# Hybrid model on eight cores: delta rule in 64x64 array tiles, attention denominators without GpSimd sums, score sums by transposes there and back

## The diff under test

In the delta rule, five products of a chunk and the step of the state run as two 64x64 tiles (`quads`) instead of four 32x32 ones (`pairs`); their left operands are written twice as wide, the foreign heads' half masked to zero, on ScalarE and VectorE. The gram product and the read of the states stay in `pairs`. In the second attention GpSimd adds nothing any more: the product with ones runs over both halves of the keys, and waits for the exponentials alone. In the feed-forward layer each half of the score sums is made of 16 accumulating 128x128 transposes, copied by ScalarE, and transposed back by two more; the keys and values are copied from PSUM to SBUF first. Two of the four expert quads are gated on ScalarE instead of VectorE, and the two quads of a half are no longer added on VectorE but in PSUM, by eight transposes. The last layer adds its residual on VectorE, and the output layer transposes it. The strings of ORDER are new throughout, and small masks are made once at the start (`of_four`, `strip_even`, `strip_minus`, `turn_wide`).

```diff
-GATED_ON_DVE = (0, 1, 2, 3)
-SCORES_ON_PE = (0, 1)
-HALVED = ()
+GATED_ON_DVE = (0, 2)
...
-            TKV = wide[:, 8 * SEQ:12 * SEQ].rearrange("p (c n) -> p c n", c=CHUNKS)
-            T_t = wide[:, 12 * SEQ:14 * SEQ].rearrange("p (c i t) -> p c i t", c=CHUNKS, i=2)
-            steps_t = wide[:, 14 * SEQ:16 * SEQ].rearrange("p (c n) -> p c n", c=CHUNKS)
+            T_t = wide[:, 0:4 * SEQ].rearrange("p (c j t) -> p c j t", c=CHUNKS, j=4)
+            steps_t = wide[:, 0:4 * SEQ].rearrange("p (c a n) -> p c a n", c=CHUNKS, a=2)
+            K_wide = wide[:, 8 * SEQ:12 * SEQ].rearrange("p (c a n) -> p c a n", c=CHUNKS, a=2)
+            TK_wide = wide[:, 12 * SEQ:16 * SEQ].rearrange("p (c a n) -> p c a n", c=CHUNKS, a=2)
+            TV_wide = arena[:, 4 * SEQ:8 * SEQ].rearrange("p (c a n) -> p c a n", c=CHUNKS, a=2)
+            TV = VX[:, 1, :].rearrange("p (c n) -> p c n", c=CHUNKS)
...
-                        pe.wait_ge(*after(L + "summed", 2 * m))
+                        pe.wait_ge(*after(L + "exp", 4 * m))
...
-                        for t in range(TT) if where == 2 or causal else (0,):
+                        for t in range(TT):
...
-                                if where == 2 or causal:
-                                    rhs = PR[:, n % RING, t * SEQ:(t + 1) * SEQ - lo]
-                                else:
-                                    rhs = PS[:, n % (RING // 2), :]
+                                rhs = PR[:, n % RING, t * SEQ:(t + 1) * SEQ - lo]
...
-                    for pair in range(HEADS // 2):
-                        yield AT + 2 * pair + 2
-                        e.wait_ge(*after("b_exp", 2 * pair + 2))
-                        if 2 * pair >= RING // 2:
-                            e.wait_ge(*after("b_weighed", (2 * pair - RING // 2) // 4 + 1))
-                        n, s = 2 * pair % RING, 2 * pair % (RING // 2)
-                        e.tensor_tensor(PS[:, s:s + 2, :], PR[:, n:n + 2, 0:SEQ], PR[:, n:n + 2, SEQ:2 * SEQ], ALU.add)\
-                            .then_inc(sem("b_summed"), 1)
...
+                def quads(pe, out, lhs, rhs, **flags):
+                    for at in range(0, P, 2 * STRIP):
+                        four = slice(at, at + 2 * STRIP)
+                        ins = pe.matmul(out[four], lhs[four], rhs[four], skip_group_check=True, **flags)
                     return ins
...
-                    e.tensor_scalar(T_t[:, :, 0, :], inverse_rows.rearrange(blocks, a=CHUNKS), odd_even[:, 0:1], None, ALU.mult)\
-                        .then_inc(sem("s_inverse_even"), 1)
+                    for j in (0, 2):
+                        ins = e.tensor_scalar(T_t[:, :, j, :], inverse_rows.rearrange(blocks, a=CHUNKS), of_four[:, j:j + 1], None, ALU.mult)
+                    ins.then_inc(sem("s_inverse_even"), 1)
...
-                    e.tensor_copy(TKV[:, CHUNKS // 2:, :], t_kv[:, CHUNKS // 2:, :]).then_inc(sem("s_tkv_kept"), 1)
+                    later = slice(CHUNKS // 2, CHUNKS)
+                    for i in range(2):
+                        e.tensor_scalar(TK_wide[:, later, i, :], t_kv[:, later, 0:STRIP], strip_even[:, i:i + 1], None, ALU.mult)
+                    e.tensor_copy(TV[:, later, :], t_kv[:, later, STRIP:]).then_inc(sem("s_tkv_kept"), 1)
                     yield 34
                     e.wait_ge(*after("s_steps"))
-                    e.tensor_tensor(steps_t, turn_ident[:, :].unsqueeze(1).broadcast_to([P, CHUNKS, STRIP]), step_ps, ALU.subtract)\
-                        .then_inc(sem("s_steps_kept"), 1)
+                    for i in range(2):
+                        ins = e.scalar_tensor_tensor(steps_t[:, :, i, :], step_ps, strip_minus[:, i:i + 1],
+                                                     turn_wide[:, i, :].unsqueeze(1).broadcast_to([P, CHUNKS, STRIP]), ALU.mult, ALU.add)
+                    ins.then_inc(sem("s_steps_kept"), 1)
...
-                        ins = pairs(e, t_kv[:, c, :], T_t[:, c], KV[:, c, :], start=True, stop=True)
+                        ins = quads(e, t_kv[:, c, :], T_t[:, c], KV[:, c, :], start=True, stop=True)
...
-                        ins = pairs(e, step_ps[:, c, :], TKV[:, c, 0:STRIP], KV[:, c, 0:STRIP], start=True, stop=True)
+                        ins = quads(e, step_ps[:, c, :], TK_wide[:, c], KV[:, c, 0:STRIP], start=True, stop=True)
...
-                        ins = pairs(e, state_ps[:, c, :], KV[:, c, 0:STRIP], TKV[:, c, STRIP:], start=(c == 0), stop=False)
+                        if c == 0:
+                            e.wait_ge(*after("s_k_wide"))
+                        ins = quads(e, state_ps[:, c, :], K_wide[:, c], TV[:, c, :], start=(c == 0), stop=False)
...
-                        pairs(e, state_ps[:, c, :], steps_t[:, c, :], states[:, c, :], start=False, stop=True).then_inc(sem("s_chunk"), 1)
+                        quads(e, state_ps[:, c, :], steps_t[:, c], states[:, c, :], start=False, stop=True).then_inc(sem("s_chunk"), 1)
                         if c == 1:
                             yield 36.2
                             for k in range(CHUNKS):
-                                pairs(e, q_less[:, k, :], TKV[:, k, 0:STRIP], reads[:, k, :], start=(k == 0), stop=True)
+                                quads(e, q_less[:, k, :], TK_wide[:, k], reads[:, k, :], start=(k == 0), stop=True)
                         if c in (2, 3):
                             yield 37.2
+                            if c == 2:
+                                e.wait_ge(*after("s_tv_wide"))
                             for k in range((c - 2) * 8, (c - 1) * 8):
-                                ins = pairs(e, out_ps[:, k, :], TKV[:, k, STRIP:], reads[:, k, :], start=False, stop=False)
+                                ins = quads(e, out_ps[:, k, :], TV_wide[:, k], reads[:, k, :], start=False, stop=False)
...
+                    yield 5
+                    e.wait_ge(*after("s_kv"))
+                    for i in range(2):
+                        ins = e.activation(K_wide[:, :, i, :], KV[:, :, 0:STRIP], ACT.Identity, bias=ZERO, scale=strip_even[:, i:i + 1])
+                    ins.then_inc(sem("s_k_wide"), 1)
...
+                    early = slice(0, CHUNKS // 2)
+                    for i in range(2):
+                        e.activation(TK_wide[:, early, i, :], t_kv[:, early, 0:STRIP], ACT.Identity, bias=ZERO, scale=strip_even[:, i:i + 1])
+                    e.activation(TV[:, early, :], t_kv[:, early, STRIP:], ACT.Copy).then_inc(sem("s_tkv_first"), 1)
+                    yield 35
+                    e.wait_ge(*after("s_tkv_first"))
+                    e.wait_ge(*after("s_tkv_kept"))
+                    for i in range(2):
+                        ins = e.activation(TV_wide[:, :, i, :], TV, ACT.Identity, bias=ZERO, scale=strip_even[:, i:i + 1])
+                    ins.then_inc(sem("s_tv_wide"), 1)
...
-                    for k, t in enumerate(SCORES_ON_PE):
-                        yield 16
-                        e.wait_ge(*after(L + "scored", k + 1))
-                        for d in range(HD):
-                            if d == 4:
-                                yield 16
-                            ins = e.matmul(half(t), K("ident"), products[t][:, d * SEQ:(d + 1) * SEQ], start=(k == 0 and d == 0), stop=(d == HD - 1),
-                                           skip_group_check=True)
-                    ins.then_inc(sem(L + "summed"), 1)
-                    for t in range(TT):
-                        sums = HEADS // 2 if t in HALVED else HEADS
-                        for g in range(0, sums, sums // 2):
+                    for t in range(TT):
+                        for block in range(0, 2 * HD, HD):
+                            yield 16
+                            if t == 0 and block == 0:
+                                e.wait_ge(*after(L + "kv_kept"))
+                            if block == 0:
+                                e.wait_ge(*after(L + "scored", t + 1))
+                            for d in range(HD):
+                                at = d * SEQ + block // HD * P
+                                ins = e.matmul(half(2 * t)[:, block // HD * P:(block // HD + 1) * P], products[t][:, at:at + P], K("ident"),
+                                               start=(block == 0 and d == 0), stop=(d == HD - 1), is_transpose=True, skip_group_check=True)
+                        ins.then_inc(sem(L + "turned"), 1)
+                    for t in range(TT):
+                        yield 17
+                        e.wait_ge(*after(L + "turned_kept", t + 1))
+                        for i in range(2):
+                            ins = e.matmul(half(2 * t + 1)[:, i * P:(i + 1) * P], turned[:, t, i * P:(i + 1) * P], K("ident"),
+                                           start=(i == 0), stop=True, is_transpose=True, skip_group_check=True)
+                        ins.then_inc(sem(L + "summed"), 1)
...
-                            yield 41.3 + 1.5 * r
```

(87 more changed lines are left out.)

103 lines of the change are left out of this document (55 added, 48 removed).

## The computation

```python
def _L0_attn_b_ref(X, W_in, b_in, W_out, b_out, gamma, beta):      # S 256, D 128, H 16
    ...
    scores = jnp.einsum('bhqd,bhkd->bhqk', q, k) / jnp.sqrt(jnp.float32(DH))
    attn = jax.nn.softmax(scores, axis=-1)
    ctx = jnp.einsum('bhqk,bhkd->bhqd', attn, v)
    ...
def _L1_attn_a_ref(...):                                           # H 8, 16 wide
    def step(S, inp):
        qt, kt, vt, bt = inp
        Sk = jnp.einsum('bhk,bhkv->bhv', kt, S)
        S = S + jnp.einsum('bh,bhk,bhv->bhkv', bt, kt, vt - Sk)
        ot = jnp.einsum('bhk,bhkv->bhv', qt, S)
        return (S, ot)
    ...
def _L1_ffn_ref(...):                                              # H 16, HD 8, E 8
    h = _rmsnorm(x, gamma1)
    q = (h @ Wq + bq).reshape(b, t, H, HD)
    kv = ((h @ Wdown + bdown) @ Wup + bup).reshape(b, t, H, 2 * HD)
    k, v = jnp.split(kv, 2, axis=-1)
    att = jnp.einsum('bthd,btgd->bthg', q, k) / np.sqrt(HD).astype(np.float32)
    att = jax.nn.softmax(att, axis=-1)
    out = jnp.einsum('bthg,btgd->bthd', att, v).reshape(b, t, D)
    x = x + (out @ Wo + bo)
    h2 = _rmsnorm(x, gamma2)
    gate = jax.nn.softmax(h2 @ Wg + bg, axis=-1)
    combined = jnp.einsum('btd,edf,bte->btf', h2, We, gate)
    return x + combined
```

## Baseline

| | us |
|---|---|
| median of 3 executions | 550.23 (548.35 to 553.21) |
| profiled execution, its own time | 549.13 |
| its span on the slowest core | 547.3 (cores 541.7 to 547.3) |
| PE busy | 468.2 (86%) |
| DVE busy | 394.5 (72%) |
| ACT busy | 285.9 (52%) |
| POOL busy | 65.1 (12%) |
| chain that ended last, by engine | PE 48%, DVE 24%, ACT 15%, DMA 6%, issue 5% |

### Its profile

The page is one execution under the profiler, slowest core; times in us unless marked ns, Lnnn a source line. Parts: engine busy times, 40 slices in busy tenths (PEclk is TensorE's granted clock), DMA queues, the critical chain, the costliest instruction groups (busy, mean ns, idle before and its releaser), DMA issues.

```text
span 547.3 us, 15156 instructions; the slowest of 8 cores (541.7 to 547.3 us)
## 1 busy us (share of the span) xinstructions
PE 468.2 (86%) x6608; PEld 308.3 (56%) x6608; DVE 394.5 (72%) x909; ACT 285.9 (52%) x564; POOL 65.1 (12%) x60
## 2 busy tenths in 40 slices
PE   5857878976779989798975897899999998989997
PEld 2422435643433545455664675777775676758864
DVE  4882435789993766858574734768998897899985
ACT  2678999961355769553342022133158878951230
POOL 9220000010045536300000000000000000000000
PEclk9977999997998999989586699799999999999999
DMA  7673000057213000120202000000000000000001
GB/s 187 214 174 80 2 1 1 2 121 193 34 41 81 2 3 3 20 31 16 43 15 35 16 12 4 5 2 2 0 1 0 2 0 2 0 1 0 11 1 30
DMA packets 34015, 18.98 MB, mean 35 GB/s; under 512 B 19164, under 2 KB 32668, under 8 KB 33244
## 3 DMA queue, kind: packets, MB, share of 16 engines
q1 hardware_dynamic: 33948, 18.00, 14.5%
HBM read 11.18 MB, written 6.72 MB: 33 GB/s over the span
## 4 chain that ended last, share of the span: by engine, by line
PE 48%; DVE 24%; ACT 15%; DMA 6%; issue 5%; SPq 1%; POOL 1%; DVEq 0%; ACTq 0%; POOLq 0%
PE ps L906 8%; PE ps L1161 7%; PE ps L486 6%; DVE arena L800 4%; PE ps L1191 4%; PE ps L1171 3%; PE ps L456 3%; PE ps L347 2%; PE ps L344 2%; DVE bands L1114 2%; ACT L242 2%; DVE bands L1124 2%; ACT arena L511 2%; ACT arena L502 2%; DMA x<-x_dram_in 2%
## 5 line engine op out<-in xcount | busy, mean ns | idle before, releaser
L1161 PE MATMUL ps<-bands,const_sb 128*128 128x256 f32 x256 | 61.9, 392 | 0.5 <-DVE bands L1114 0.5
L456 PE MATMUL ps<-bands 128*128 128x256 bf16 (+1 forms) x256 | 47.4, 279 | 16.9 <-ACT arena L502 9.1
L1161 PEld LDWEIGHTS ps<-bands,const_sb 128*128 128x128 f32 x256 | 48.8, 195 | 9.6 <-DVE bands L1114 2.4
L511 ACT ACTIVATE arena<-ps,eps 128x512 f32<-128x512 f32 x64 | 41.8, 684 | 19.0 <-PE ps L456 18.7
L800 DVE TENSOR_REDUCE arena<-ps 128x2 f32<-128x512 f32 x64 | 41.0, 683 | 10.5 <-PE ps L753 10.4
L822 POOL TENSOR_TENSOR arena<-arena 128x512 f32<-128x512 f32 x32 | 39.9, 1274 | 55.7 <-PE ps L486 34.2
L456 PEld LDWEIGHTS ps<-bands 128*128 128x128 bf16 x256 | 18.1, 102 | 48.3 <-ACT arena L502 17.8
L906 PE MATMUL ps<-arena,bands 32*32 32x32 f32 (+1 forms) x1984 | 33.6, 202 | 12.8 <-DVE arena L984 6.7
L906 PEld LDWEIGHTS ps<-arena,bands 32*32 32x32 f32 x1984 | 27.0, 121 | 26.3 <-issue 16.6
L636 DVE TENSOR_TENSOR arena<-arena,const_sb 128x1024 f32<-128x1024 f32 x16 | 19.5, 1223 | 28.4 <-ACT arena L509 28.4
L1114 DVE TENSOR_TENSOR bands<-arena,ps 128x2048 f32<-128x2048 f32 x16 | 35.9, 2283 | 2.6 <-PE ps L1153 2.5
(11 more groups left out here) (267 smaller groups left out, 931.0 us busy)
## 6 DMA issues: line engine op xcount, KB each, us to landing
bands<-q_out SPq DMA_DIRECT2D x8, 384.0 KB, 4.6
w_sb<-weights_dram SPq DMA_DIRECT2D x1, 2284.0 KB, 15.4
q_out<-arena SPq DMA_DIRECT2D x8, 192.0 KB, 2.1
bands<-k_out SPq DMA_DIRECT2D x4, 384.0 KB, 5.3
q_out<-arena SPq DMA_DIRECT2D x8, 128.0 KB, 2.1
const_sb<-consts_dram SPq DMA_DIRECT2D x1, 768.0 KB, 9.9
k_out<-arena SPq DMA_DIRECT2D x4, 192.0 KB, 2.1
const_sb<-consts_dram SPq DMA_DIRECT2D x1, 592.0 KB, 8.3
```

What stands on the lines that cost most here:

```text
L456: ins = pe.matmul(ps[:, BANK, t * SEQ:(t + 1) * SEQ - lo], KX[:, hk, t * P:(t + 1) * P], QX[:, h, lo:SEQ], start=True, stop=True)
L511: act.activation(PR[:, n % RING, 0:width], scores, ACT.Exp, scale=scale, bias=ZERO)\
L1161: ins = e.matmul(half(t), K("ident"), products[t][:, d * SEQ:(d + 1) * SEQ], start=(k == 0 and d == 0), stop=(d == HD - 1), skip_group_che ...
```

## A guess before measuring

The prediction took TensorE to bound nearly every stage the change touches and counted its time: 550 - 19 (feed-forward layers) + 9 (denominators) - 12 (delta rule) = 528 us, between 513 and 545.

## On the chip

New time over old: 1.0233, so slower.

The changed kernel takes 562.55 us (561.06 to 564.58, 5 executions), the kernel before 550.23 us beside it: a ratio of 1.0233, with a 95% interval of 1.0198 to 1.0267. It is 12 us slower, where 22 us less were forecast.

A forecast was written before the change was run, and what follows sets the result against it.

The forecast's parts named there:

- Delta rule: Chunk products and state step: 1488 records of 64-wide tiles replace 2976, at 17 to 30 ns each; 12 us off expected.
- The masked copies: Delta rule: the copies lengthen each lane's chain; they add 8 us only in the prediction's slower case.
- Denominators: Second attention: 128 more strip records cost 11 us more on a busy TensorE; 9 us back expected.
- Feed-forward layers: Score sums by transposes save 26 us of TensorE time, expert sums add some 4; 19 us off expected.
- The trip there and back: Score sums: adds a ScalarE copy and a turn back, overlapped by four lanes; feared at eight times 2 us.
- The strongest way to a slower kernel: 64-wide tiles over twice a 32-wide one, copies 8 us, trip waited in full, denominators 11 against 26 gained: about 559 us.
- The chance of 0.04: Whole kernel: the chance given to it being slower; faster by over 1% had 0.89, within 1% 0.07.

## Looking back

### Why the prediction was wrong

The prediction said 528 us, faster by 22, as a sum of TensorE's time: 19 us off in the feed-forward layers, 9 on for the denominators, 12 off in the delta rule. The kernel took 562.55 us, slower by 12.

**The main cause.** TensorE has no less to do than before, and does more of it at half clock. Its work, busy time with that at half clock counted half, is 434.3 us after and 431.8 before (medians of eight cores): the 64x64 tiles of the delta rule add 14 us of it, the product with ones 6, and the feed-forward layers save some 16. The half clock adds 13 us more than before (47.7 against 34.4), and only 8 us of idle time is saved. On the slowest core, which sets the time, the half clock adds 24 us more (58.2 against 34.6), and idle time is 10 us and work 2 us less: that is the 12 us. Its mean granted clock was 0.880 to 0.886 in every execution, and 0.907 to 0.926 in 31 of 32 executions of the kernel before.

Put in one after another, the parts cost this. The denominators on TensorE: 546.23 us, 4 us less. The new feed-forward layers and the new order behind the first attention, which were not measured apart: 558.99 us, 13 us more, the largest step. The new delta rule: 558.01 us, nothing. The new order of the start: 562.55 us, 5 us more. The price of a part depends on what is there already. Put into the kernel before by itself, the new delta rule costs 3.3% (569.38 us), the same with 32x32 tiles 0.7% (553.49 us), so that the shape of the tiles costs 2.6%, 14 us; with 32x32 tiles put back into the changed kernel, its time stays (563.67 us). In neither place does the delta rule give the 12 us of the forecast.

**Delta rule, forecast 12 us less: the step that failed first.** The prediction took 17 ns for a record of a 32x32 tile and at most 30 ns for one of a 64x64 tile. Within one order of work the records took 17 and 49 ns: 2976 in 51.3 us against 1488 in 72.6 us. Half the instructions cost four tenths more. The error was to take the instruction as the unit of cost. Four small tiles share the array at a time and only two large ones do: from the start times over eight cores at full clock, 32x32 records with 16 or 32 columns moved follow each other 9 ns apart in the mean, 64x64 ones 29, 30 and 30 ns apart with 16, 32 and 64 columns moved. That the number of columns moved does not matter points to loading the weights, twice as many columns of them, half of them zeros; this was not tried by itself. The Trainium skill, TensorEngine Tiling (Array Packing), section Theoretical Speedup, gives up to 2x for one dimension of at most 64 and up to 4x for one of at most 32. The trace agrees in direction: from 32x32 to 64x64 the distance between records grows from 15 to 30 ns with 64 columns moved, twice, and from 9 to 30 with fewer, over three times.

**The masked copies, forecast to lengthen each lane's chain a little:** in line with what was measured. With the copies made and the tiles left at 32x32 the kernel took 553.49 us, 0.7% more; the work is the same, idle time and half clock are 3 and 2 us more.

**Denominators, forecast 9 us more: wrong in sign.** In the order of before they won 0.7% (546.23 us). The records were sized twice too high, 6 us of work in place of 11, and TensorE was not full in that stage as the share of 49.94 of 55 us suggested: idle time fell by 7 us and what the half clock adds by 2. Two things went away with GpSimd's sums. They had stood between an exponential and the product that needs it, though TensorE's waits for GpSimd came to only 0.7 us. And they had slowed VectorE, a matter that the prediction left out: an operation on two 128x256 f32 tiles in SBUF took it 418 ns with GpSimd at rest and 892 ns with GpSimd adding, one from PSUM the same either way, and over the whole kernel it was busy 11.5 us less (383.0 against 394.5). Which of the two won the time was not tried.

**Feed-forward layers, forecast 19 us less: the work was right, the time was not.** Between two kernels that differ in these layers and in the order alone, TensorE's work fell by 16.5 us, and their profiled spans differ by 11.4 the other way (times 546.23 and 558.99 us). The step that failed is the one that every term rests on, that TensorE bounds the stage and its busy time is the time. Of what was saved, all came back as idle time (15.8 us) and half clock (12.5 us). Most of the idle time lies from 235 to 430 us, chiefly in the delta rule, where on the slowest core TensorE stood still for issue, with nothing that the profile shows to wait for, 13 times, 15.7 us, against 8 times, 7.6 us, in the old order. In 43 of 94 gaps over 0.8 us (eight cores, 250 to 400 us, changed kernel with 32x32 tiles) a block of instructions was being fetched by DMA, and TensorE went on 1.4 us after it landed, in the median. With the 64x64 tiles of the changed kernel, half the instructions, none of 26 gaps had one. That these gaps are fetches is argued from this, not shown by an experiment. The gaps themselves say why the parts don't add up: with the old order the 64x64 tiles cost 14 us, with the new order nothing (1.0233 with them, 1.0253 without), since 15 us of work went and 17 us of idle time came. The trip there and back, which the prediction feared, was hardly waited for by TensorE: 1.0 to 1.6 us a core ahead of the turns back.

**The clock.** It was put at nothing in the sum, without a reason. The time at half clock rose from 82 to 107 us a core in the median. It grew by 19 us in the first 115 us, where little but the order is new, and by 8 between 235 and 430 us, where most of it lies in both kernels, and fell by 8 in between. From the last weighting of the first feed-forward layer to that of the second, the half clock adds nothing in the four kernels with the old layers in the old order, and 1.7 us in the four with the new layers in the new order; in the two kernels of 634 us that exchange the layers alone it adds 9.3 us with the old and 22.1 us with the new. The Trainium skill, TensorE: Matmul & The Clock Gate, Part 4: PE-mode transpose, says that the full clock does not engage for transposes. The 1.7 us and the 22.1 us lean that way, but the measurement speaks against the rule itself: of 1,904 transposes of the score sums that followed another of their kind, over eight cores, 1,723 ran at full clock, 109 ns apart in the median, and 167 at half clock, 213 ns apart (the other 14 lie across a change of the clock).

**The order of the start: left out.** With the old order up to the end of the first attention the changed kernel took 558.01 us, 1.0137 in place of 1.0233: the new order costs about 5 us there, and in the window from 31 to 53 us the clock was 0.50 with it and 0.69 without.

The strongest way to a slower kernel, as the prediction put it, had 64x64 tiles that cost over twice a 32x32 one, 8 us for copies and a trip back waited for in full, 559 us. Its first condition was met (49 against 17 ns), and the time came out near it, but by luck: the copies cost 4 us, the trip back was waited for 1.0 to 1.6 us, and half clock and waits for issue, which it did not have, made up the rest. The chance of 0.04 was too small.

What stays open: how the half clock and idle time divide between the new order and the new feed-forward layers. Two kernels that exchanged the layers alone took 634 us in both directions, because the strings of lanes made for them left TensorE idle for 130 us; they confirm that the layers save 19 to 22 us of TensorE's work, and say nothing on the time.

### What to carry to other kernels

A record of a small tile has no fixed price: multiply what a tile costs by how many run at a time, and find a row for the new shape, or a bound from the nearest larger one, before halving the count of instructions counts as a gain. An engine busy for nine tenths of a stage in which lanes interleave is not yet what bounds it: time taken off it came back as idle time and half clock here, and time put on it was free in the second attention. When work is moved off an engine, look at the engines beside it too: with GpSimd's sums gone VectorE was faster. Where the order of the work is written out by hand, a new order is a change of its own and is to be measured with the old work.

### What the runs showed of the hardware

- 64x64 f32 tiles, two at a time, start 29 to 30 ns apart at full clock and 53 to 55 ns at half clock, whether 16, 32 or 64 columns are moved; 32x32 tiles, four at a time, 9 ns with 16 or 32 columns and 15 ns with 64, at full clock.
- f32 transposes of 128x128 ran at full clock in 1,723 of 1,904 cases, 109 ns apart.
- Many short instructions go with waits in which the profile shows nothing to wait for: with 3,646 records in 143 us TensorE stood still for issue 12 times, up to 2.5 us each; with half as many in the same products, never.
- A VectorE operation on two 128x256 f32 tiles in SBUF, with its result there, took 418 ns with GpSimd at rest and 892 ns with GpSimd adding; a reduction of 128x512 from PSUM took 682 and 684 ns.
- The order in which the same pieces are issued moved the time of a kernel from 546 to 634 us.
